# A gated attention layer: GpSimd adds each head pair's cross part of v's low half to the low half, 24 matmuls in place of 32 for the output projection, and another order of the filling work

**Profile.** One profiled execution on the slowest core, in us unless ns is written; L12 is line 12 of the kernel. 1 busy time (PEld: TensorE's weight loads), 2 busy tenths in 40 slices (PEclk: granted clock), 3 DMA queues, 4 the chain that ended last, 5 costly groups with the idle time before them and its releaser, 6 DMA issues.

```text
span 856.5 us, 15301 instructions
## 1 busy us (share of the span) xinstructions
PE 758.8 (89%) x5378; PEld 688.9 (80%) x5378; DVE 625.0 (73%) x1715; ACT 564.9 (66%) x1437; POOL 263.8 (31%) x426
## 2 busy tenths in 40 slices
PE   4519989999999999998999999999999999999776
PEld 3416878888988888887988888888888888889676
DVE  4567976959687786958697786959596886869550
ACT  4214668676776867686776767686776768677631
POOL 2035233241413333241413333331513233331423
PEclk9855989999999999999999999999999999999998
DMA  7700433415242434325142434325152334334000
GB/s 229 170 0 1 110 82 84 116 46 145 53 105 68 110 88 116 90 61 143 40 109 66 108 89 116 90 68 137 39 130 61 92 88 116 88 84 106 20 7 19
DMA packets 76259, 74.67 MB, mean 87 GB/s; under 512 B 10917, under 2 KB 75142, under 8 KB 76182
## 3 DMA queue, kind: packets, MB, share of 16 engines
q1 hardware_dynamic: 76182, 73.69, 33.9%
HBM read 14.02 MB, written 4.19 MB: 21 GB/s over the span
## 4 chain that ended last, share of the span: by engine, by line
DVE 44%; PE 27%; ACT 17%; issue 6%; POOL 2%; SPq 2%; DMA 1%; POOLq 0%; ACTq 0%; DVEq 0%
DVE neg_max L648 9%; DVE probs L660 8%; ACT probs L744 7%; PE g_ps L804 6%; PE g_ps L806 6%; PE g_ps L805 6%; DVE pt_lo L587 6%; DVE ot_lo L587 5%; DVE inv_sums L658 3%; DVE v L563 3%; ACT xt L730 3%; ACT L744 2%; PE g_ps L849 2%; DVE q_stage L563 2%; PE sp_ps L836 2%
## 5 line engine op out<-in xcount | busy, mean ns | idle before, releaser
L744 ACT ACTIVATE probs<-sp_ps,neg_max 128x333 f32<-128x333 f32 x256 | 138.4, 541 | 187.6 <-DVE neg_max L648 185.2
L648 DVE TENSOR_REDUCE neg_max<-sp_ps 128x1 f32<-128x333 f32 x256 | 126.1, 493 | 72.5 <-PE sp_ps L829 71.1
L836 PE MATMUL sp_ps<-ident,probs 128*128 128x128 f32 (+1 forms) x768 | 134.8, 285 | 36.0 <-DVE probs L660 33.6
L836 PEld LDWEIGHTS sp_ps<-ident,probs 128*128 128x128 f32 (+1 forms) x768 | 90.3, 145 | 72.5 <-DVE probs L660 64.7
L768 ACT ACTIVATE pt_hi<-sp_ps 128x384 fp32r<-128x384 f32 x256 | 124.7, 487 | 31.3 <-PE sp_ps L836 31.3
L587 DVE TENSOR_TENSOR pt_lo<-sp_ps,pt_hi 128x384 fp32r<-128x384 f32 x256 | 140.1, 547 | 0.6 <-ACT pt_hi L768 0.6
L829 PE MATMUL sp_ps<-k_full,q_full 128*128 128x334 f32 x512 | 134.0, 344 | 0.0
L660 DVE TENSOR_SCALAR probs<-probs,inv_sums 128x333 f32<-128x333 f32 x256 | 109.4, 427 | 9.0
L849 PE MATMUL g_ps<-pt_hi,v 128*128 128x256 f32 (+1 forms) x384 | 109.4, 314 | 0.0
L849 PE MATMUL g_ps<-pt_lo,v 128*128 128x256 f32 (+1 forms) x384 | 98.7, 284 | 0.0
L482 POOL TENSOR_SCALAR neg_mean<-moments 128x3 f32<-128x3 f32 x16 | 3.1, 195 | 289.0 <-DVE moments L616 289.0
(11 more groups left out here) (127 smaller groups left out, 2010.1 us busy)
## 6 DMA issues: line engine op xcount, KB each, us to landing
q_full<-q_stage SPq DMA_DIRECT2D x256, 128.0 KB, 2.8
k_full<-k_stage SPq DMA_DIRECT2D x128, 167.0 KB, 3.0
x_in<-in_x SPq DMA_DIRECT2D x16, 256.0 KB
rows<-in_x SPq DMA_DIRECT2D x16, 256.0 KB, 3.3
out<-rows SPq DMA_DIRECT2D x32, 128.0 KB, 2.3
c_in<-in_ctx SPq DMA_DIRECT2D x16, 77.0 KB
rows<-in_L_xattn_Wkv SPq DMA_DIRECT2D x2, 512.0 KB, 5.3
wfc_in<-in_L_ffn_W_fc SPq DMA_DIRECT2D x1, 1024.0 KB, 8.8
```

The lines of the kernel that those rows point to most:

```text
L648: nc.vector.tensor_reduce(neg_max[:, s % 4:s % 4 + 1], sp_ps[n % SHARED][:, 0:KEYS], AX.X, ALU.max, negate=True).then_inc(max_ready, 1)
L744: nc.scalar.activation(probs[s % 2][:, :], sp_ps[n % SHARED][:, 0:KEYS], ACT.Exp, bias=neg_max[:, s % 4:s % 4 + 1], accum_out=sums[:, s:s ...
L836: last = nc.tensor.transpose(sp_ps[n % SHARED][0:KROWS[c], c * P:(c + 1) * P], probs[n % 2][:, c * P:c * P + KROWS[c]], ident[:, :])
```

**Timings so far.**

- median of 3 runs: 860.69 us
- the profiled execution, its time and span: 858.31 us, 856.5 us
- granted TensorE clock, mean: 0.962 of full speed
- TensorE matmul busy: 758.8 us, 89%, 5378 instructions
- VectorE busy: 625.0 us, 73%, 1715 instructions
- ScalarE busy: 564.9 us, 66%, 1437 instructions
- GpSimd busy: 263.8 us, 31%, 426 instructions
- chain that ended last: VectorE 44%, TensorE 27%, ScalarE 17%, issue 6%

**Task.**

```python
lat = layernorm(layernorm(x)) * w_lat + b_lat      # 256 positions
med = layernorm(ctx) * w_med + b_med               # 77 positions
q = lat @ Wq                                       # 8 heads of 64
k, v = split(concat(lat, med) @ Wkv)               # 333 keys
attn = softmax(q @ k.T * 8)                        # a head at a time
x = x + tanh(g_xattn) * ((attn @ v) @ Wo)          # 512 -> 256
y = layernorm(x)
h = gelu(y @ fake_quant(W_fc).T + b_fc + 2 * (y @ A_fc.T) @ B_fc.T)   # 256 -> 1024
out = x + tanh(g_ffn) * (h @ fake_quant(W_proj).T + b_proj
                         + 2 * (h @ A_proj.T) @ B_proj.T)
```

**Modification.** ScalarE still copies ot_minor out of PSUM. Once the second head of a pair has its low half, VectorE signals with a small memset, and GpSimd adds the pair's ot_minor to its low half (64 adds of 128 x 256 in all); the output projection waits for the four adds of its row and leaves the ot_minor matmuls out. The order in FILL is another: LN goes to step 0, XT to the front of step 4 with WO of the first tile behind it and XS behind that, the four FC into two groups of two (steps 9 and 11), and steps 3 and 10 are left without a fill. The banks that XT took are set free one by one, by the semaphore that counts the copies into xt, in place of one for both.

```diff
--- before.py
+++ after.py
@@ -51,21 +51,21 @@
 
 
 FILL = [
-    [("PJ", -2, 0, 0), ("PJ", -2, 0, 1)],
-    [("PJ", -2, 0, 2), ("LN", 1)],
-    [("PJ", -2, 0, 3)],
-    [("PJ", -2, 1, 0), ("PJ", -2, 1, 1)],
-    [("WO", -1, 0)],
+    [("LN", 1), ("PJ", -2, 0, 0)],
+    [("PJ", -2, 0, 1)],
+    [("PJ", -2, 0, 2), ("PJ", -2, 0, 3), ("PJ", -2, 1, 0)],
+    [],
+    [("XT", 1), ("PJ", -2, 1, 1), ("WO", -1, 0), ("XS", 1)],
     [("WO", -1, 1)],
-    [("XT", 1), ("XS", 1), ("PJ", -2, 1, 2)],
-    [("YT", -1), ("PJ", -2, 1, 3)],
-    [("K", 1, 0), ("K", 1, 1), ("FC", -1, 0), ("FC", -1, 1), ("FC", -1, 2), ("FC", -1, 3)],
-    [("Q", 1, 0)],
+    [("PJ", -2, 1, 2), ("K", 1, 0)],
+    [("PJ", -2, 1, 3), ("YT", -1)],
+    [("K", 1, 1)],
+    [("FC", -1, 0), ("FC", -1, 1), ("Q", 1, 0)],
+    [],
+    [("K", 1, 2), ("FC", -1, 2), ("FC", -1, 3), ("K", 1, 3)],
     [("V", 1, 0)],
+    [("Q", 1, 1)],
     [("V", 1, 1)],
-    [("K", 1, 2)],
-    [("K", 1, 3)],
-    [("Q", 1, 1)],
     [("V", 1, 2)],
 ]
 PJ_PARTS = 4
@@ -229,7 +229,7 @@
         pt_hl = [[sb(f"pt{r}_{p}", [P, KT, N], F32R) for p in ("hi", "lo")] for r in range(2)]
 
         ot_hl = [sb(f"ot_{p}", [P, IT + 1, N], F32R) for p in ("hi", "lo")]
-        ot_minor = sb("ot_minor", [P, IT + 1, N], F32R)
+        ot_minor = sb("ot_minor", [P, IT + 1, N])
 
         rows = sb("rows", [P, 4, RT, D])
         x1 = [rows[:, a, :, :] for a in range(2)]
@@ -244,7 +244,7 @@
         h = sb("h", [P, FT, N])
         h_place = next_place()
         h_hl = [sb(f"h_{p}", [P, FT, N], F32R) for p in ("hi", "lo")]
-        scratch = sb("scratch", [P, RT + 4])
+        scratch = sb("scratch", [P, RT + 5])
 
         def flat(t):
             return t[:, :, :].rearrange("p a n -> p (a n)")
@@ -304,6 +304,7 @@
         pt_split = sem("pt_split")
         o_full = sem("o_full")
         o_hi_ready = sem("o_hi_ready")
+        o_pair_split, o_pair_summed = sem("o_pair_split"), sem("o_pair_summed")
         x1_ready = sem("x1_ready")
         y_ready = sem("y_ready")
         bias_ready = sem("bias_ready")
@@ -513,9 +514,20 @@
                 pool.wait_ge(*own())
                 nc.gpsimd.tensor_tensor(w, q, w, ALU.add).then_inc(quant_ready, 1)
 
+
+            def sum_of_minor(place):
+
+                pool.wait_ge(o_pair_split, tok.due(o_pair_split))
+                nc.gpsimd.tensor_tensor(ot_hl[1][:, place, :], ot_hl[1][:, place, :].bitcast(F32), ot_minor[:, place, :],
+                                        ALU.add).then_inc(o_pair_summed, 1)
+
             def iteration(b):
                 parity = b % 2
-                for fill in PLAN[b]:
+                for s, fill in enumerate(PLAN[b]):
+                    n = b * STEPS + s - 1
+                    last_head = units(n)[2]
+                    if last_head is not None and last_head % 2:
+                        sum_of_minor(output_place((n - 4) // STEPS, last_head // 2))
                     for name, rel, args, k in fill:
                         if name == "LN":
                             layer_norm()
@@ -653,6 +665,8 @@
                         attention_lo(transposed(n - 2), pt_hi_ready, pt_split)
                     if last_head is not None:
                         attention_lo(head_output(n - 1), o_hi_ready, g_free[OUTPUT_BANK[n - 1]])
+                        if last_head % 2:
+                            nc.vector.memset(scratch[:, RT + 4:RT + 5], 0.0).then_inc(o_pair_split, 1)
                     if scores:
                         dve.wait_ge(exp_ready, tok.due(exp_ready))
                         nc.vector.reciprocal(inv_sums[:, s:s + 1], sums[:, s:s + 1]).then_inc(vector_self, 1)
@@ -729,10 +743,8 @@
                     for j, cols in enumerate((slice(0, N), slice(N, KEYS))):
                         last = nc.scalar.activation(xt[:, t, cols], g_ps[k][:, cols], ACT.Identity,
                                                     scale=affine_w[:, j, t:t + 1], bias=affine_b[:, j, t:t + 1])
-                last.then_inc(xt_ready, 1)
-                act.wait_ge(xt_ready, tok.due(xt_ready))
-                for k in banks:
-                    act.sem_inc(g_free[k], 1)
+                    last.then_inc(xt_ready, 1)
+                act.wait_ge(xt_ready, tok.due(xt_ready, DT))
 
             def iteration(b):
                 parity = b % 2
@@ -784,8 +796,9 @@
 
                 for k in ks:
                     if k in busy:
-                        busy.pop(k)
-                        pe.wait_ge(g_free[k], tok.due(g_free[k]))
+
+                        free = xt_ready if busy.pop(k) == "XT" else g_free[k]
+                        pe.wait_ge(free, tok.due(free))
 
             def settle_stages(*names):
 
@@ -896,14 +909,12 @@
                 elif name == "WO":
                     if args[0] == 0:
                         settle_stages("O")
+                        pe.wait_ge(o_pair_summed, tok.due(o_pair_summed, IT))
                     take(k, name)
                     places = [output_place(row + rel, c) for c in range(IT)]
                     for c, place in enumerate(places):
-                        nc.tensor.matmul(g_ps[k][:, 0:D], ot_minor[:, place, args[0] * P:(args[0] + 1) * P],
-                                         wo_hl[0][:, c, :], start=c == 0, stop=False)
-                    for c, place in enumerate(places):
                         last = three_pass(g_ps[k][:, 0:D], pair(ot_hl, slice(0, P), place, slice(args[0] * P, (args[0] + 1) * P)),
-                                          pair(wo_hl, slice(0, P), c, slice(0, D)), start=False, stop=c == IT - 1)
+                                          pair(wo_hl, slice(0, P), c, slice(0, D)), start=c == 0, stop=c == IT - 1)
                     last.then_inc(g_to_vector, 1)
                 elif name == "YT":
                     pe.wait_ge(y_ready, tok.due(y_ready, RT))
```

**Predicted.** No single engine bounds a row; the path moves between them, so only TensorE work ending a step last counts. Terms 0.6 + 0.5 + 0.9 + 0.1 - 0.2 - 0.2 = 1.7 us a row, 27 us for 16 rows: 833; predicted 834, range 816 to 856.

**Outcome.** New time over old: 1.0252, so slower.

The changed kernel took 882.28 us (median, 881.86 to 883.30) against 860.36 us (859.63 to 862.69) for the kernel before, run beside it: a ratio of 1.0252, 95% interval 1.0230 to 1.0273. It is 22 us slower where about 27 us less was forecast, and outside the range.

What follows compares the result with a forecast made beforehand.

Steps and rivals of the forecast that it cites:

- The adds would cost only a memset of 0.06 us and a hand-over: GpSimd adds of ot_minor: each estimated at 0.76 us on GpSimd; VectorE's memset charged 4 x 0.06 us a row, -0.2.
- Eight matmuls less a row: Output projection without its ot_minor matmuls: 0.6 us a row gained, with 0.94 us a row as the bound.
- Half a microsecond a row of the projection's wait: Output projection's 0.91 us wait for the head's low half: work put ahead of it brings 0.5 us a row back.
- The new order: Reordered fills: 0.9 and 0.1 us a row gained, -0.2 for split groups and empty steps.
- the term for the split groups and the empty steps: First products in two groups cost less, but two empty steps expose the softmax chain: -0.2 us a row.
- the copies that make xt: ScalarE copies of xt and its split, on the chain before, run under the projection's matmuls: about 0.9 us a row gained.
- The transpose of y: TensorE's transpose of y no longer stands 0.7 us for its bank, 9.3 us in all.
- The strongest rival: Projection's six hand-overs by five engines and empty steps stall: 0.9 and 0.5 not gained, about 872 us; slower 0.09.
- the 0.9 and 0.5: Gains a row from xt copies under the projection's matmuls (0.9 us) and from the projection's shorter low-half wait (0.5 us).
- two stalls of 1.2: Projection hand-overs and empty steps, with little TensorE work over the softmax chain: 2 x 1.2 us lost.

**Why the prediction was wrong.**

The main cause of the loss is where the GpSimd adds fall in time. (The sum stands below for these 64 adds of ot_minor with their memset, their waits and the 128 matmuls that they replace.) Each starts as VectorE is about to scale the probabilities, an instruction that reads and writes SBUF, and that instruction then takes 0.77 us in place of 0.40: 23 us more busy time over the kernel than with the new order alone (140.2 against 116.8 us), on the chain from one step's probabilities to the next. Three changes to the kernel show it:

- With all 64 adds cut from 256 columns to 4, it took 865.4 us in place of 882.3.
- With only the last add of each row cut, it took 876.8 us, though TensorE's wait for that add fell from 9.7 to 1.8 us, just as with all of them cut. The 11.4 us between these two are thus not the wait of the projection.
- With the release of the add moved behind the scaling of the probabilities, and nothing taken out, it took 863.9 us. The projection then waited longer, 17.5 us. A part of this gain may be that the releasing memset, too, no longer stands in front of the scaling.

Of the 24 us that the sum costs on top of the new order, about 17 are thus the slowed instruction with a share of the projection's wait. The other 5 to 7 us are the memset and the hand-overs (865.4 and 863.9 against 858.4 us with the new order alone); they were not taken apart.

Step by step, by what was forecast:

- **The adds would cost only a memset of 0.06 us and a hand-over.** This is the step that failed, in sign and size. I priced the add on its own engine (0.76 us by the bias add of the same shape; 0.73 measured) and never asked what VectorE does beside it. The trace of before had the answer: a probs instruction took between 0.394 and 1.33 us there, with a mean of 427 ns over a median of 396; one of 0.69 us lies beside a cast on GpSimd. The adds whole in the new order cost 24 us (858.4 us without them, 882.3 with); 16.9 us of that went when they were cut from 256 columns to 4.
- **Eight matmuls less a row were to bring 0.6 us a row.** No gain showed. With all hand-overs, narrow adds and the 128 matmuls gone the kernel took 865.4 us; with the matmuls and without any sum, 858.4 us. The chain runs through VectorE and ScalarE in the new order (TensorE 8%, where it was 27%), so most of what is taken from TensorE is probably time in which it would wait anyway. No run took the matmuls out without the hand-overs, so their own worth is not shown.
- **Half a microsecond a row of the projection's wait was to come back.** The new order alone did take it away: TensorE waited 0.8 us for a low half in place of 11.1. The memset and the add put 9.7 us in its place, so 0.09 us a row came back. I had taken two steps and a group of matmuls to be about as long as this longer hand-over, and they are shorter. In the old order, without them, the wait grew to 26.9 us, and the sum alone took 903.5 us against 862.3.
- **The new order was to bring 0.8 us a row, 13 us in all.** It is worth 4 us: 858.4 against 862.3 us (ratio 0.9967). What I left out of the term for the split groups and the empty steps (-0.2 us a row) is that cutting the four gelus' group in two makes ScalarE load its function tables four times a row in place of two, 1.283 us each. With the gelu of the second group replaced by the identity, which brought no loads of its own, the changed kernel went from 882.3 to 861.8 us, with the probabilities' scaling as slow as ever (147.7 us). The other terms came in part: in the changed kernel VectorE's idle time before xt_lo (its split of the transposed next row, xt) fell from 29.5 to 10.1 us, but the copies that make xt still stand whole on the chain (1.54, 0.77 and 0.85 us in one row). The transpose of y, which had stood 9.3 us for its bank and 4.4 for y, stood 3.9 us with the new order alone; the sum brought that back to 9.6 us.
- **The strongest rival was that hand-overs and empty steps stall TensorE, about 872 us.** It had the direction and not the cause. Its time was also added up wrongly: the forecast gain of 1.7 us a row, less the 0.9 and 0.5 that would not come, less two stalls of 1.2, is -2.1 us a row, which makes 894 us and not 872. That 882 lies between the two is luck. The order with both empty steps, alone, is faster than the old one though TensorE waits 25 us more for the probabilities. The hand-overs are in the small rest: with the add placed well, the sum still costs 863.9 - 858.4 = 5.5 us.

Between the traces and the experiments I took the table loads for the main cause, as they are new, whole on the chain and 38.5 us in sum. The kernel with the new order alone refuted that. They cost 20 us in the changed kernel, and yet the new order with all of them is 4 us faster than the old one; the adds have nothing that pays for them. Without the extra loads 20.4 us go, with the adds narrow 16.9, and VectorE and ScalarE take turns on the chain, so the two may not simply add. A run with both taken out was not made, so what they are worth together stays open.

**What to carry to other kernels.**

Work moved to GpSimd is not priced on GpSimd alone: look which VectorE instruction it will run beside, and release it so that it falls next to VectorE work that reads PSUM. In the trace of the kernel before, the mean of the scaling's times (427 ns) over its median (396 ns) was the sign that this already happened. When a fill is reordered, count the changes of ScalarE between functions of different tables in the new order, before anything else is counted. Where the chain has left TensorE, as here (27% of it before, 8% after), don't count on fewer matmuls: 128 of them less showed no gain.

**What was unexpected of the hardware.**

- A GpSimd instruction on 256 or 512 columns that began first held VectorE's SBUF-to-SBUF scaling up until it had ended: 0.77 us beside the 0.73 us adds in place of 0.40, and up to 1.23 us in the changed kernel, beside a longer instruction. The scaling ended 0.19 us (median) behind the add in 62 cases. A one-input cast did it too, in the kernel before (0.69 us). One instruction of 0.87 us on 3 elements a partition did not (0.396 us). The row maximum and pt_lo, which have an operand in PSUM, kept their 0.49 and 0.55 us. The busy time of VectorE rises with it, so the loss looks like work and not like a wait.
- In the kernel with the sum in the old order the granted clock fell from 1.00 to 0.50 (2.4 to 1.2 GHz) for about 3.4 us shortly after TensorE had stood 1.84 us in front of the projection, and it did so eight times between 150 and 750 us, behind eight of the twelve such waits (1.84 to 1.97 us); behind the other four it stayed at 1.00. In the kernel before and in the changed kernel, where the same wait is 0.91 and about 1.05 us, it stayed at 1.00 over that time. Whether the wait is what lowered the clock was not tried; if so, 1 us more of waiting costs more than itself. It may be part of why 41 us is more than the longer probs (22.6 us) and the longer wait (15.8 us) together, with 128 matmuls less to do.
